# Two attention blocks on eight cores: other orders on all engines in the prologue, between the layers and at the end, and a wait for each term of the projections

**Trace summary.** One profiled execution on the slowest core, in us unless ns is written; L12 is line 12 of the kernel. 1 busy time (PEld: TensorE's weight loads), 2 busy tenths in 40 slices (PEclk: granted clock), 3 DMA queues, 4 the chain that ended last, 5 costly groups with the idle time before them and its releaser, 6 DMA issues.

```text
span 524.5 us, 8474 instructions; the slowest of 8 cores (521.4 to 524.6 us)
## 1 busy us (share of the span) xinstructions
PE 494.7 (94%) x2656; PEld 379.2 (72%) x2656; DVE 402.8 (77%) x742; ACT 366.5 (70%) x705; POOL 360.6 (69%) x456
## 2 busy tenths in 40 slices
PE   0898999999999999999989989999999999999997
PEld 0677767777777777767668866777777777776775
DVE  2754789899899898885394469888998998988733
ACT  1354778788888888876232657888888888887730
POOL 0560677888888888887263147788888888888820
PEclk9999999999999999999999999999999999999999
DMA  7115575556666656612000737656555555652213
GB/s 211 61 44 157 111 125 108 126 116 137 136 135 140 138 114 141 122 41 51 1 1 1 200 76 135 121 121 102 127 125 124 137 115 115 116 111 50 45 33 144
DMA packets 91291, 55.25 MB, mean 105 GB/s; under 512 B 73072, under 2 KB 73200, under 8 KB 91248
## 3 DMA queue, kind: packets, MB, share of 16 engines
q1 hardware_dynamic: 90816, 54.29, 47.6%
q10 hardware_dynamic: 432, 0.42, 0.4%
HBM read 10.65 MB, written 2.10 MB: 24 GB/s over the span
## 4 chain that ended last, share of the span: by engine, by line
PE 81%; DVE 7%; ACT 4%; POOL 3%; DMA 2%; issue 2%; SPq 1%; POOLq 0%; ACTq 0%
PE ps_s L920 19%; PE ps_t L937 14%; PE ps_qk L857 13%; PE ps_pv L977 8%; PE ps_s L1016 5%; PE ps_pv L956 4%; PE ps_s L868 4%; PE ps_s L896 4%; PE ps_pv L967 3%; PE ps_pv L962 2%; DVE neg_max L718 2%; ACT probs L518 2%; DMA xin<-x 1%; PE ps_qk L1016 1%; POOL probs L357 1%
## 5 line engine op out<-in xcount | busy, mean ns | idle before, releaser
L380 POOL TENSOR_SCALAR probs<-probs,row_inv 128x1024 f32<-128x1024 f32 x128 | 143.8, 1124 | 65.4 <-DVE row_inv L724 59.6
L718 DVE TENSOR_REDUCE neg_max<-ps_s 128x1 f32<-128x1024 f32 x128 | 154.2, 1205 | 0.1
L518 ACT ACTIVATE probs<-ps_s,neg_max 128x1024 f32<-128x1024 f32 x128 | 143.4, 1120 | 10.8 <-DVE neg_max L718 7.7
L920 PE MATMUL ps_s<-k_lh,q_parts 128*128 128x512 f32 x512 | 148.8, 412 | 0.7 <-ACT probs L518 0.6
L730 DVE TENSOR_TENSOR probs_t_low<-ps_t,probs_t 128x384 f16<-128x384 f32 x256 | 129.6, 547 | 4.0 <-ACT probs_t L529 3.6
L529 ACT ACTIVATE probs_t<-ps_t 128x384 fp32r<-128x384 f32 x256 | 111.6, 489 | 25.8 <-PE ps_t L937 24.7
L937 PEld LDWEIGHTS ps_t<-cst,probs 128*128 128x128 f32 x768 | 90.2, 140 | 26.7 <-issue 5.7
L937 PE MATMUL ps_t<-cst,probs 128*128 128x128 f32 x768 | 105.8, 273 | 3.8 <-DVE probs_t_low L730 3.6
L920 PEld LDWEIGHTS ps_s<-k_lh,q_parts 128*128 128x128 f32 x512 | 87.0, 189 | 12.3 <-ACT probs L518 1.1
L395 POOL TENSOR_TENSOR pair<-probs,pair 128x256 f16<-128x256 f32 x128 | 86.8, 678 | 10.7
L857 PE MATMUL ps_qk<-xn,wqk 128*128 128x512 f32 x336 | 86.3, 392 | 3.3 <-DVE wqk L657 3.3
(11 more groups left out here) (72 smaller groups left out, 505.0 us busy)
## 6 DMA issues: line engine op xcount, KB each, us to landing
k_lh<-qk_part SPq DMA_DIRECT2D x64, 128.0 KB, 2.3
q_parts<-qk_part SPq DMA_DIRECT2D x32, 256.0 KB, 3.1
q_parts<-qk_part SPq DMA_DIRECT2D x64, 128.0 KB, 3.2
raw<-weights SPq DMA_DIRECT2D x31, 256.0 KB, 3.5
pair_t<-pair SPq DMA_TRANSPOSE x128, 2.5
out<-xin SPq DMA_DIRECT2D x8, 256.0 KB, 2.2
xin<-x SPq DMA_DIRECT2D x3, 512.0 KB, 11.9
xin<-x SPq DMA_DIRECT2D x2, 256.0 KB, 7.1
```

What stands on the lines that cost most here:

```text
L380: nc.gpsimd.tensor_scalar(probs[:, s, :], probs[:, s, :], row_inv[:, g % 4:g % 4 + 1], PROB_SCALE, ALU.mult, ALU.mult).then_inc(s_norm, 1)
L518: nc.scalar.activation(probs[:, g % LAG, :].rearrange("p (b n) -> p b n", b=2), ps_s[:, b:b + 2, :], ACT.Exp, bias=neg_max[:, g % 4:g % 4 ...
L718: nc.vector.reduce_max(neg_max[:, g % 4:g % 4 + 1], ps_s[:, b:b + 2, :], AX.XY, negate=True).then_inc(s_max, 1)
L920: last = nc.tensor.matmul(ps_s[:, b + k, :], q_parts[:, w, s, P * qt:P * qt + P], k_lh[:, s, HALF * k:HALF * k + HALF], start=w == 0, stop ...
```

**Starting point.**

| | before |
|---|---|
| time, median of 3 runs | 525.01 us (524.92 to 543.91) |
| profiled execution: its time | 526.52 us |
| its span, slowest core (core 4) | 524.6 us (all cores 521.4 to 524.6) |
| TensorE busy, core 4 | 493.6 us, 94% |
| VectorE busy | 402.2 us, 77% |
| ScalarE busy | 366.9 us, 70% |
| GpSimd busy | 361.9 us, 69% |
| chain that ended last: TensorE, VectorE, ScalarE, GpSimd, DMA | 81%, 7%, 4%, 3%, 2% |

**Computes.**

```python
def group_norm(x, w, b):                       # 32 groups of 16 channels
    xg = x.reshape(B, 32, C // 32, H, W)
    mu = xg.mean(axis=(2, 3, 4), keepdims=True)
    var = xg.var(axis=(2, 3, 4), keepdims=True)
    xn = ((xg - mu) * jax.lax.rsqrt(var + 1e-5)).reshape(B, C, H, W)
    return xn * w[None, :, None, None] + b[None, :, None, None]

def layer(x, ...):                             # x: (8, 512, 32, 32) f32; two such layers
    xn = group_norm(x, norm_w, norm_b)
    q, k, v = (1x1 convolutions of xn, 8 heads of 64 channels, T = 1024 positions)
    w = softmax(einsum('bct,bcs->bts', q, k) / 8)          # per head
    a = einsum('bts,bcs->bct', w, v)
    return x + einsum('oc,bchw->bohw', proj_w, a) + proj_b
```

**Modification.** The two terms of a projection after the first get waits of their own: each matmul of `project_parts` waits for the high or low part that it reads, where before all three waited for the low parts. The order of these matmuls is written out term by term. ScalarE makes a weight's high half ahead of the input's in the prologue, and the weight of the next head ahead of V; VectorE takes that weight's low half ahead of V too. GpSimd and VectorE change the order of statistics, coefficients and low parts; the statistics of a tile are taken by halves. The output tiles come in another order, and SyncE starts the next weights' loads before it stores the first query and key.

```diff
@@ -61,7 +61,7 @@
-OUT_TILES = ((0, 0), (1, 0), (0, 1), (1, 1), (2, 0), (2, 1), (3, 0), (3, 1))
+OUT_TILES = ((0, 0), (1, 0), (2, 0), (0, 1), (1, 1), (2, 1), (3, 0), (3, 1))
 OUT_DONE = [max(j for j, (o, _) in enumerate(OUT_TILES) if o == ct) + 1 for ct in range(CT)]
 OUT_PIECE_AT = {55: (0, 0), 57: (0, 1), 58: (0, 2), 61: (1, 0), 62: (1, 1), 63: (1, 2)}
@@ -311,9 +311,9 @@
                                        pair[:, g % LAG, :, :].rearrange("p w n -> p (w n)")).then_inc(s_pair[g % 4], 16)
             for n in range(N):
-                put_qk(n, 0, 0)
                 for i in range(RAW):
                     next_unit(n, i)
+                put_qk(n, 0, 0)
                 put_qk(n, 0, 1)
                 next_unit(n, RAW)
                 for g in range(G):
@@ -364,13 +364,21 @@
                 nc.gpsimd.tensor_tensor(parts[:, 1, :], raw[:, i % RAW, :], parts[:, 0, :].bitcast(F32),
                                         ALU.subtract).then_inc(s_wlow, 1)
-            for ct in range(CT):
-                gn_rstd(0, ct)
-                gn_apply(0, ct)
-                if ct == 0:
-                    pool.wait_ge(s_wlow, 1)
-                weight_low(-1, FIRST_V + ct)
+            gn_rstd(0, 0)
+            gn_apply(0, 0)
+            pool.wait_ge(s_wlow, 1)
+            weight_low(-1, FIRST_V)
+            gn_rstd(0, 1)
+            gn_apply(0, 1, 0)
+            weight_low(-1, FIRST_V + 1)
+            gn_apply(0, 1, 1)
+            gn_rstd(0, 2)
+            gn_apply(0, 2)
+            gn_rstd(0, 3)
+            gn_apply(0, 3, 0)
+            weight_low(-1, FIRST_V + 2)
+            gn_apply(0, 3, 1)
+            weight_low(-1, FIRST_V + 3)
             for n in range(N):
                 def normalise(g):
@@ -430,7 +438,7 @@
                     for ct in range(CT - 1):
                         weight_low(n, FIRST_V + ct)
                     for ct in range(CT):
-                        if ct == 2:
+                        if ct == CT - 1:
                             weight_low(n, FIRST_V + CT - 1)
                         gn_rstd(n + 1, ct)
                         gn_apply(n + 1, ct)
@@ -461,13 +469,13 @@
             nc.scalar.dma_start(cst[:, :, :], consts).then_inc(s_const, 16)
             nc.scalar.dma_start(par[:, :, :], small).then_inc(s_par, 16)
             nc.scalar.dma_start(raw[:, FIRST_NEXT % RAW, :], weights[0, 0]).then_inc(s_raw[FIRST_NEXT % RAW], 16)
+            weight_high(-1, FIRST_NEXT)
             gn_high(0, 0, 0)
-            weight_high(-1, FIRST_NEXT)
+            weight_high(-1, FIRST_V)
             gn_high(0, 0, 1)
-            weight_high(-1, FIRST_V)
             for ct in range(1, CT):
+                weight_high(-1, FIRST_V + ct)
                 gn_high(0, ct, 0, 1)
-                weight_high(-1, FIRST_V + ct)
             act.wait_ge(s_par, 16)
             act.wait_ge(s_qkshift, 1)
@@ -550,6 +558,7 @@
                                          ACT.Copy).then_inc(s_ohigh, 1)
+                weight_high(n, 0)
                 qk_high(0)
                 v_one(0)
@@ -560,7 +569,6 @@
                 qk_high(1)
                 for t in (4, 5, 6):
                     v_high(t)
-                weight_high(n, 0)
                 v_high(7)
                 for g in range(G + LAG):
@@ -591,32 +599,46 @@
         @block.vector
         def _(dve):
-            def gn_stats(m, ct, *halves):
+            def gn_part(m, ct, k):
                 if m:
-                    dve.wait_ge(s_y, NP * (m - 1) + OUT_DONE[ct])
-                for k in halves or (0, 1):
-                    if m == 0 and (ct == 0 or k == 0):
-                        dve.wait_ge(s_x[ct][k], 16)
-                    last = nc.vector.bn_stats(bn_part[:, ct, k, :], xin[:, ct, HALF * k:HALF * k + HALF])
-                if halves == (0,):
-                    return
-                last.then_inc(s_bnpart, 1)
+                    dve.wait_ge(s_y, NP * (m - 1) + OUT_TILES.index((ct, k)) + 1)
+                elif ct == 0 or k == 0:
+                    dve.wait_ge(s_x[ct][k], 16)
+                last = nc.vector.bn_stats(bn_part[:, ct, k, :], xin[:, ct, HALF * k:HALF * k + HALF])
+                if k:
+                    last.then_inc(s_bnpart, 1)
+            def gn_stats(m, ct):
+                for k in (0, 1):
+                    gn_part(m, ct, k)
+                gn_mean(m, ct)
+            def gn_mean(m, ct):
                 dve.wait_ge(s_bnpart, CT * m + ct + 1)
                 nc.vector.bn_aggr(bn_mv[:, ct, :], bn_part[:, ct, :, :].rearrange("p k s -> p (k s)")).then_inc(
                     s_stats, 1)
-            def gn_spread(m, ct):
+            def gn_dev(m, ct):
                 dve.wait_ge(s_gmean, CT * m + ct + 1)
                 nc.vector.tensor_tensor(g_dev[:, ct:ct + 1], bn_mv[:, ct, 0:1], gn_bank(ct)[:, 0:1],
                                         ALU.subtract).then_inc(s_dev, 1)
+            def gn_square(m, ct):
                 dve.wait_ge(s_dev, CT * m + ct + 1)
                 nc.vector.scalar_tensor_tensor(g_spread[:, ct:ct + 1], g_dev[:, ct:ct + 1], g_dev[:, ct:ct + 1],
                                                bn_mv[:, ct, 1:2], ALU.mult, ALU.add).then_inc(s_spread, 1)
+            def gn_spread(m, ct):
+                gn_dev(m, ct)
+                gn_square(m, ct)
             def gn_var(m, ct):
...
@@ -756,15 +780,15 @@
                     nc.vector.scalar_tensor_tensor(out_tile(j), out_bank(j), par[:, n, P_BIAS + o:P_BIAS + o + 1],
                                                    out_tile(j), ALU.add, ALU.add).then_inc(s_y, 1)
+                weight_low(n, 0)
+                v_minus_one(0)
                 qk_low(0)
-                for t in range(KD):
-                    v_minus_one(t)
-                for t in range(KD, 4):
+                v_minus_one(1)
+                v_low(2)
+                v_low(3)
+                qk_low(1)
+                for t in range(4, QT):
                     v_low(t)
-                qk_low(1)
-                for t in range(max(4, KD), QT):
-                    v_low(t)
-                weight_low(n, 0)
                 for g in range(G + LAG):
                     if qk_piece(g - 1) and qk_piece(g - 1)[2] == 3 * CT:
                         qk_low(qk_piece(g - 1)[0])
@@ -783,38 +807,48 @@
                         dve.wait_ge(s_partial, n + 1)
                         nc.vector.tensor_tensor(out_tile(0), ps_qk[:, :], out_tile(0), ALU.add).then_inc(s_joined, 1)
-                add_residual(0)
                 out_sum(NG - 1)
+                for j in range(3):
+                    add_residual(j)
                 if n == N - 1:
-                    for j in range(1, NP):
+                    for j in range(3, NP):
                         add_residual(j)
                 else:
                     m = n + 1
-                    for j in (1, 2, 3):
-                        add_residual(j)
-                    gn_stats(m, 0)
-                    gn_stats(m, 1)
+                    gn_part(m, 0, 0)
+                    gn_part(m, 1, 0)
+                    add_residual(3)
+                    gn_part(m, 0, 1)
+                    gn_mean(m, 0)
+                    add_residual(4)
+                    gn_part(m, 1, 1)
+                    gn_mean(m, 1)
                     gn_spread(m, 0)
+                    add_residual(5)
                     gn_var(m, 0)
-                    add_residual(4)
+                    gn_part(m, 2, 0)
                     gn_coeffs(m, 0)
-                    add_residual(5)
                     gn_spread(m, 1)
                     add_residual(6)
                     gn_var(m, 1)
                     gn_low(m, 0)
                     gn_coeffs(m, 1)
-                    gn_stats(m, 2)
+                    gn_part(m, 2, 1)
+                    gn_mean(m, 2)
+                    gn_part(m, 3, 0)
+                    gn_spread(m, 2)
+                    gn_low(m, 1, 0)
+                    gn_var(m, 2)
                     add_residual(7)
-                    gn_spread(m, 2)
-                    gn_low(m, 1)
-                    gn_stats(m, 3)
-                    gn_var(m, 2)
                     gn_coeffs(m, 2)
+                    gn_part(m, 3, 1)
+                    gn_mean(m, 3)
+                    gn_low(m, 1, 1)
                     gn_spread(m, 3)
-                    gn_low(m, 2)
+                    gn_low(m, 2, 0)
                     gn_var(m, 3)
+                    gn_low(m, 2, 1)
                     gn_coeffs(m, 3)
                     gn_low(m, 3)
@@ -869,34 +903,31 @@
                                                 start=j == 0, stop=j == 3 * CT - 1)
                     last.then_inc(s_v, 1)
-                def project_parts(ct, *tiles):
+                def project_parts(ct, tiles, terms=(0, 1, 2)):
                     for tile in tiles:
-                        if tile < 2:
-                            pe.wait_ge(s_xlow, parts_done(n, ct, tile))
```

(151 more changed lines are left out.)

**Outcome.** The edit saved 1.6% of the run time.

The changed kernel takes 516.68 us (median of 4 runs, 516.36 to 516.90) against 525.11 us: a ratio of 0.984, 95% interval 0.9821 to 0.986, so 7.4 to 9.4 us less. Timed once more in another set of runs, it was at 0.9831 (0.9814 to 0.9848). The profiled execution took 516.76 us.

The account below looks back on a forecast made before the run. TensorE was taken to set the time, the loop being bound by it; 1.8 + 0.7 + 3.2 + 1.0 + 0.2 = 6.9 us, less 0.9, left 6.0 us gained: 519.0 us, between 515.5 and 523.0.

Parts of the forecast that it names:

- the first matmul: Prologue, first projection: with a wait per term it can run at about 13.9 instead of 15.91 us; 1.8 us less.
- the boundary between the layers: Between the layers: interleaving statistics and residuals, with V terms pulled forward, wins about half of TensorE's idle time; 1.0 us less.
- Loop entry: Start of the loop: making the next head's weight low half before V removes both query-key waits; 3.2 us less.
- Rest of the prologue: Before the loop, after the first projection: finer terms in another order fill TensorE's idle time; about 0.7 us less.
- End: End of the kernel: hardly changed; at most 0.2 us less.
- The 0.9 us taken off for terms that wait anew: Deduction from the summed gain: terms that wait where the old order didn't cost 0.9 us.
- The strongest way to be slower: In-order TensorE: one term waiting for a late operand holds all behind it; with a starved loop start, about 528 us.

**Why the prediction was right, and where its steps missed.**

The main cause: TensorE sets the time in these stages, and the change removed its idle time there. From the first projection to the last matmul it stood still for 12.5 us before and 6.3 after (sums of the stage medians), and with the waits between the layers a stretch at half clock went that cost a core 1.6 us more. How much that stretch adds to the kernel's time, which goes by the slowest core, is not shown: in the profile before, the slowest core had none (524.6 us), and the next had one (524.5). The forecast of 519.0 us (515.5 to 523.0) had the direction and, in the main, the mechanism. But it is partly luck that 516.7 lies in the range: it summed to 6.0 us less where the medians moved 8.4, and the terms erred both ways, the first matmul 1.2 too high, the boundary between the layers 2.8 too low.

- *Loop entry (the next head's weight halves made ahead of V), 3.2 us: right.* Both waits for that weight, 3.3 us on the page before, are 0.0 after. The loops took 1.7 and 1.5 us less; with this part alone put into the old kernel, they took 3.0 us less in all, and the loop gave nothing back.
- *Between the layers, 1.0 us: mis-sized, it was 3.8.* The prediction read two stretches with 2.1 us of idle time and hoped for half. The two stages held 2.8, of which 2.1 went. And the step took a wait to cost its own length: on seven of eight cores the granted clock fell to 0.50 for 3.41 us behind it. With the waits of the old kernel filled by small matmuls, and nothing else changed, that stretch was gone and the stage took 30.1 us instead of 31.7 on the four cores that no other lower clock touched. With the changed kernel's orders between the layers and at the end put back to the old ones, the stages and the half clock were as before.
- *First matmul, 1.8 of 2.0 us: the step that failed, it was 0.6 (0.9 in a second profile).* It put the whole gap between the input's high half and the first projection down to the wait for the low half. The timeline of the kernel before, core 4, puts only 0.83 us down to that wait; ahead of it TensorE stood until 14.49 for the statistics of the second tile, whose group sum is written ahead of the projection:

```profile
14.49 0.59 PE L831 MATMUL ps_t<-bn_mv,cst 128*128 128x1 f32 x2 [2.85 <-DVE bn_mv L609]
...
15.91 1.65 PE L896 MATMUL ps_qk<-xn,wqk 128*128 128x512 f32 x3 [0.83 <-DVE xn L643]
```

  The timeline of the changed kernel, core 0, has the same group sum ahead of it:

```profile
11.36 0.42 ACT L464 ACTIVATE wqk<-raw 128x256 fp32r<-128x256 f32 x1 [7.93 <-DMA raw<-weights]
...
11.98 0.80 ACT L453 ACTIVATE xn<-xin,g_shift,g_scale 128x512 fp32r<-128x512 f32 x1
...
13.12 0.59 PE L865 MATMUL ps_t<-bn_mv,cst 128*128 128x1 f32 x2 [2.85 <-DVE bn_mv L623]
...
13.57 1.74 PE L927 MATMUL ps_qk<-xn,wqk 128*128 128x512 f32 x3
```

  The high half is there at 12.78, but TensorE works in order, and the group sum waits until 13.12 for VectorE, so that the projection starts at 13.57. ScalarE, too, now begins with the weight, which landed at 11.36, and starts the input's high half at 11.98, not at once when its coefficients are there (11.63). Whether the projection placed ahead of that group sum would win the rest was not tried.
- *Rest of the prologue, 0.7 us: right in idle time*, which went from 1.04 to 0.35. The stage itself was 0.8 shorter in the profiles compared, but its length varies by 0.6 from profile to profile: with the old prologue it took 33.36, 32.89 and 32.77 us in three profiles, with the new one 32.53, 32.24 and 32.62. With the old orders and the new waits the kernel was 1.7 us slower than the changed one.
- *End, at most 0.2 us: too small*, 0.7, idle time from 0.65 to 0.23.
- *The 0.9 us taken off for terms that wait anew: too much.* In the prologue no term waits for a low half, and between the layers one does, for 0.3 us. The strongest way to be slower, one late term that holds all behind it, is what the new order does without its fine waits: with all terms of the projections waiting for the low halves again, the prologue took 5.4 us more than in the changed kernel and the time was 525.92 us, against 526.65 us of the old kernel on that chip.

**What to carry to other kernels.**

On an engine that works in order, a finer wait and a new order are one change. Here the finer waits with the old order left the stages between the layers as they were, and the new order with the old waits left TensorE idle for 3.6 us there, more than the old kernel's 2.8; both together left 0.8. Write the work whose operands are there ahead of the instruction that waits, and give it a wait for those operands only. Price a wait of TensorE by what follows it too: look at the granted clock, core by core, behind it.

**What the runs showed that was not expected.**

- Waits of 0.7, 0.43 and 1.05 us, none longer, were enough for the granted clock to fall to 0.50 for 3.41 us behind them, on seven cores of eight in the old kernel, and on two of eight in a kernel with the same waits there. Nor does the longest wait decide: in the new order with the old waits TensorE stood for 0.5, 1.1 and 1.5 us between the layers (core 4), and no core's clock fell there.
- In all eight profiles the first 6 to 16 projection matmuls of every core took over 600 ns each (mostly 628, 774 to 797 at most, against 388 later), until 15.9 to 24.1 us into the span; the rows print a granted clock of 1.00 there, but the trace's first record of it begins only where these end (21.68 us on core 1 of before, where it is the first 12). So the first matmuls of an earlier start take that long too. The Trainium skill ("TensorE: Matmul & The Clock Gate", section "What's actually happening") has it that "the default state is throttled, and activity releases the throttle"; the durations agree.
- With small matmuls in the old kernel's waits, all four cores of one die stood at a granted clock of 0.81 for 15.24 us. The Trainium skill ("TensorE: Matmul & The Clock Gate", section "Seeing it yourself") names a peak-current limit that takes a die to 13/16 of the clock under dense matmuls on three cores, and advises to budget for that rate. In the other seven profiles no core has a record at 0.81, with TensorE busy for 94 to 96% of the span on all eight cores, so for these executions the measurement decides for the full clock.
